# Q and K of fourteen heads by seven products ahead of attention, with V alone filling it

## The diff under test

For heads 0 to 13, Q and K are made ahead of attention in 21 rounds: 7 of Q and 14 of K (7 for each half of the rows), each two heads by 1,024 columns over the whole contraction. A round is seven products of eight matmuls over half the contraction each, on sums and differences of weight blocks and of x blocks that VectorE makes, and with combinations that ScalarE and VectorE make in PSUM. The results go to DRAM (`k_scr`, `q_scr`) and a head's K and Q are loaded back before its steps. Attention is filled by the 48 V blocks that are left, taken out by ScalarE without a bias; V's bias is added by ScalarE behind the division of the head's output (`pool_out`). Heads 14 and 15 are made inside attention as before. The first 16 V blocks come in a changed order. The adding of bo to x moves from attention into the rounds. The score bounds of heads 0 to 13 are made in two batches.

```diff
--- before.py
+++ after.py
...
-V_SEQ = ([(0, b) for b in range(8)] + [(1, b) for b in range(8)]
-         + [(0, b) for b in range(8, 16)] + [(1, b) for b in range(8, 16)]
+V_SEQ = ([(0, b) for b in range(8, 16)] + [(1, b) for b in range(8, 16)]
          + [(c, b) for c in (2, 3) for b in range(16)])
 V_POS = {cb: n for n, cb in enumerate(V_SEQ)}
-V_JOBS = [4, 3, 3, 2, 3, 3, 3, 3, 4, 4, 4, 4, 4, 0, 0, 0]
...
+V_JOBS = [8, 4, 4, 4, 3, 3, 3, 3, 3, 3, 3, 3, 4, 0, 0, 0]
+INIT_ORDER = [4, 5, 6, 7, 0, 1, 2, 3]
+PAIRS = 7
+QR = ([(kind, p, 0) for p in range(PAIRS) for kind in ("q", "k")]
+      + [("k", p, 1) for p in range(PAIRS)])
+NQ = len(QR)
+NORM_COL = {("k", 0): 0, ("k", 1): 16, ("q", 0): 32}
...
+        xraw = [{"11": H[:, o + 8192:o + 12288], "12": H[:, o:o + 4096],
+                 "21": H[:, o + 12288:o + 16384], "22": H[:, o + 4096:o + 8192]}
+                for o in (0, 16384)]
...
+        def q_weights(n, m):
+            b = wq_raw[phys(n)]
+            return {1: wq_two[n % 2][:, 1], 2: wq_two[n % 2][:, 0], 3: b[:, 3], 4: b[:, 1],
+                    5: wq_one(n), 6: b[:, 2], 7: b[:, 0]}[m]
...
+            def store_heads(r):
+                kind, p, own = QR[r]
+                e.wait_ge(aq_out, 2 * r + 2)
+                dst = (q_scr[2 * p:2 * p + 2] if kind == "q" else
+                       k_scr[2 * p:2 * p + 2, :, 1024 * own:1024 * own + 1024])
+                e.dma_start(out=dst.rearrange("h p c -> p h c"),
+                            in_=ost[r % 2].rearrange("p (h c) -> p h c", h=2),
+                            ).then_inc(s_st[r % 2], 16)
+            def load_head(h):
+                e.dma_start(out=kbuf[h], in_=k_scr[h]).then_inc(s_kl[h % 2], 16)
+                e.dma_start(out=qbuf[h % 2], in_=q_scr[h]).then_inc(s_ql[h % 2], 16)
...
+            for r in range(NQ):
+                for i in pieces_of(r):
                     if i >= 2:
                         e.wait_ge(s_xbo[i % 2], 16 * (i // 2))
                     e.dma_start(out=xpiece[i % 2],
                                 in_=xn[half(i // 4, 128), half(i % 4, 512)],
                                 ).then_inc(s_xp[i % 2], 16)
-                if i > 0:
-                    e.wait_ge(d_xbo, i)
-                    e.dma_start(out=xbo_scr[half((i - 1) // 4, 128), half((i - 1) % 4, 512)],
-                                in_=xpiece[(i - 1) % 2]).then_inc(s_xbo[(i - 1) % 2], 16)
+                if r > 0:
+                    store_heads(r - 1)
+                for i in pieces_of(r):
+                    e.wait_ge(d_xbo, i + 1)
+                    e.dma_start(out=xbo_scr[half(i // 4, 128), half(i % 4, 512)],
+                                in_=xpiece[i % 2]).then_inc(s_xbo[i % 2], 16)
+                if r == 17:
+                    e.wait_ge(s_st[0], 16 * 8)
+                    e.wait_ge(s_st[1], 16 * 7)
+                    e.wait_ge(pq_m7, 15)
+                    load_head(0)
+                    load_head(1)
...
+            for n in range(NQ):
+                if n == 1:
+                    e.wait_ge(pe_part, 24)
+                elif n == 2:
+                    e.wait_ge(pe_part, 40)
+                elif n > 2:
+                    e.wait_ge(pq_m7, n - 2)
+                kind, p, _ = QR[n]
+                load(W[:, half(phys(n), 4096)], wpair[p if kind == "q" else PAIRS + p],
+                     s_wu[n % 3])
+                if 2 <= n < 10:
+                    load_x(6 + n)
...
+            def first_v(c, blk, g, fresh, last):
+                t.wait_ge(s_x[g if blk < 4 else 4 + g], 16)
+                t.wait_ge(s_wv1[g] if c else s_wv[g], 16)
+                slabs = wv1_first if c else wv_first
+                for i in range(4 * g, 4 * g + 4):
+                    ins = t.matmul(bank[blk], x_t(blk // 4, i)[:, half(blk % 4, 128)],
+                                   slabs[g][:, half(i % 4, 512)],
+                                   start=(fresh and i == 4 * g), stop=(last and i == 4 * g + 3))
+                if last:
+                    ins.then_inc(pe_part, 1)
...
+            def q_product(r, m):
+                ops = xq_side[QR[r][2]][m]
+                for i in range(8):
+                    ins = t.matmul(qbank(r, BANK_OF[m]), q_weights(r, m)[:, half(i, 128)],
+                                   ops[:, half(i, 512)], start=(m in (3, 4) and i == 0),
+                                   stop=True, skip_group_check=True)
+                return ins
+            def q_m67(r):
+                t.wait_ge(aq_u, r + 1)
+                if r == 0:
+                    t.wait_ge(dq_xs, 5)
+                if r == 14:
+                    t.wait_ge(dq_xs, 10)
+                q_product(r, 6)
+                q_product(r, 7).then_inc(pq_m7, 1)
...
+            for r in range(NQ):
+                if r > 0:
+                    q_m67(r - 1)
+                t.wait_ge(s_wu[r % 3], 16 * (r // 3 + 1))
+                if r < 2:
+                    t.wait_ge(d_v, 10 if r == 0 else 16)
+                else:
+                    t.wait_ge(aq_out, 2 * r - 3)
+                if r in (0, 14):
+                    t.wait_ge(dq_xs, 1 if r == 0 else 6)
+                q_product(r, 4).then_inc(pq_m4, 1)
+                if r == 0:
+                    t.wait_ge(d_v, 11)
+                if r >= 2:
+                    t.wait_ge(aq_out, 2 * r - 2)
+                if r in (0, 14):
+                    t.wait_ge(dq_xs, 2 if r == 0 else 7)
+                q_product(r, 3).then_inc(pq_m3, 1)
+                t.wait_ge(aq_s4, r + 1)
+                t.wait_ge(dq_w, r + 1)
+                q_product(r, 2)
+                if r == 19:
+                    t.wait_ge(aq_out, 2 * r - 1)
+                    all_norms(0, 8, 1, qbank(r - 1, 0))
+                t.wait_ge(dq_t, r + 1)
+                if r in (0, 14):
+                    t.wait_ge(dq_xs, 3 if r == 0 else 8)
+                q_product(r, 1).then_inc(pq_m1, 1)
+                q_product(r, 5).then_inc(pq_m5, 1)
+                if r == 19:
+                    t.wait_ge(d_nprod, 1)
+                if r > 0:
+                    head_norms(r - 1, qbank(r - 1, 0))
+            q_m67(NQ - 1)
...
+            def v_out(c, blk):
+                a.wait_ge(pe_v, V_POS[c, blk] + 1)
+                if c == 3 and blk == 0:
+                    a.wait_ge(pe_av, 64)
+                a.activation(out=v_blk(c, blk), in_=bank[JOB_BANK["v", c, blk]],
+                             func=AF.Copy).then_inc(a_v, 1)
+            def pool_out(h):
+                a.wait_ge(d_norm, h + 1)
+                a.activation(out=pool_a[h], in_=avraw if h < 15 else avraw15,
+                             func=AF.Identity, bias=bv_sb[:, h:h + 1]).then_inc(a_pool, 1)
...
+            def q_s4(r):
+                a.wait_ge(pq_m4, r + 1)
+                if r >= 2:
+                    a.wait_ge(dq_t, r - 1)
+                a.activation(out=s4q[r % 2], in_=qbank(r, 1), func=AF.Copy).then_inc(aq_s4, 1)
+            def q_u(r):
+                a.wait_ge(pq_m1, r + 1)
+                a.activation(out=qbank(r, 3), in_=qbank(r, 0), func=AF.Copy).then_inc(aq_u, 1)
+            def q_c(r):
+                a.wait_ge(pq_m5, r + 1)
+                if r >= 2:
+                    a.wait_ge(dq_f, r - 1)
+                    a.wait_ge(pq_norm, r - 1)
+                a.activation(out=cbuf[r % 2].bitcast(F32), in_=qbank(r, 1, 2),
+                             func=AF.Copy).then_inc(aq_c, 1)
+            def heads_out(r, k):
+                kind, p, _ = QR[r]
+                scale, bias = (qsc, bqs) if kind == "q" else (sinv, bks)
+                hd = 2 * p + k
+                a.wait_ge(dq_f, r + 1)
+                if r >= 2:
+                    a.wait_ge(s_st[r % 2], 16 * (r // 2))
+                a.activation(out=ost[r % 2][:, half(k)], in_=qbank(r, 2 - 2 * k, 2),
+                             func=AF.Identity, scale=scale[:, hd:hd + 1],
+                             bias=bias[:, hd:hd + 1]).then_inc(aq_out, 1)
+            def heads_square(r):
...
-            def v_out(c, blk, b):
-                v.wait_ge(pe_v, V_POS[c, blk] + 1)
-                if c >= 2 and blk == 0:
-                    v.wait_ge(s_bv[c % 2], 32)
-                    v.wait_ge(pe_av, 64 * (c - 1))
-                v.tensor_add(v_blk(c, blk), bank[b], bv_bc[c % 2]).then_inc(d_v, 1)
...
+            def weight_sums(n):
+                b = wq_raw[phys(n)]
+                v.wait_ge(s_wu[n % 3], 16 * (n // 3 + 1))
+                if n >= 2:
+                    v.wait_ge(pq_m5, n - 1)
+                v.tensor_add(wq_two[n % 2], b[:, 2:4], b[:, 1:2].to_broadcast([128, 2, 1024]))
+                v.tensor_add(wq_one(n), b[:, 3], b[:, 0])
                 v.drain()
+                v.tensor_sub(b[:, 0:3:2], b[:, 0:3:2], b[:, 1:4:2]).then_inc(dq_w, 1)
+            def q_sum(r):
+                v.wait_ge(pq_m3, r + 1)
+                v.wait_ge(aq_s4, r + 1)
+                if r >= 2:
+                    v.wait_ge(aq_out, 2 * r - 3)
```

(243 more changed lines are left out.)

387 lines of the change are left out of this document (202 added, 185 removed).

## What the kernel has to compute

```python
# b, s, d = 4, 2048, 2048; h, dh = 16, 128
q = (x @ Wq.T + bq).reshape(b, s, h, dh)
k = (x @ Wk.T + bk).reshape(b, s, h, dh)
v = (x @ Wv.T + bv).reshape(b, s, h, dh)
q = q * cos(rot); k = k * sin(rot)              # rot = helix_rotation by head
scores = einsum("bshd,bthd->bhst", q, k) / sqrt(dh) * spiral_weight[head]
out = einsum("bhst,bthd->bshd", softmax(scores), v).reshape(b, s, d)
x = layernorm(x + out @ Wo.T + bo)
hidden = gelu(x @ proj1.T + proj1_bias)          # d_hidden = 8192
x = layernorm(x + hidden @ proj2.T + proj2_bias)
```

## The kernel as it stood

| | before |
|---|---|
| median of 3 runs (range) | 1738.59 us (1738.54 to 1739.17) |
| span of the profiled execution, slowest core | 1737.1 us |
| cores' spans | 1734.4 to 1737.1 us |
| TensorE matmul busy | 1698.2 us, 98% |
| VectorE busy | 1101.7 us, 63% |
| ScalarE busy | 681.6 us, 39% |
| chain that ended last | TensorE 94%, DMA 2%, ScalarE 1%, VectorE 1% |

### Profiler output for the unedited kernel

The page is one execution under the profiler, slowest core; times in us unless marked ns, Lnnn a source line. Parts: engine busy times, 40 slices in busy tenths (PEclk is TensorE's granted clock), DMA queues, the critical chain, the costliest instruction groups (busy, mean ns, idle before and its releaser), DMA issues.

```text
span 1737.1 us, 26859 instructions; the slowest of 8 cores (1734.4 to 1737.1 us)
## 1 busy us (share of the span) xinstructions
PE 1698.2 (98%) x9557; PEld 917.9 (53%) x9690; DVE 1101.7 (63%) x1315; ACT 681.6 (39%) x767; POOL 171.2 (10%) x216
## 2 busy tenths in 40 slices
PE   6999999999999999998999999999999999999997
PEld 2444444444444444443444485766758485766743
DVE  4525566666555565568876785756657575756757
ACT  0035556555555545567234322223131322223124
POOL 3001000000001001101141200000000000000000
PEclk9999999999999999999999999999999999999999
DMA  9954423233336224429554746465564646455564
GB/s 134 168 101 68 97 67 74 67 74 73 80 73 99 61 58 73 70 45 151 141 211 105 169 74 97 76 95 83 89 95 77 98 74 98 76 95 82 90 98 194
DMA packets 46176, 167.04 MB, mean 96 GB/s; under 512 B 4908, under 2 KB 4960, under 8 KB 42336
## 3 DMA queue, kind: packets, MB, share of 16 engines
q0 software_dynamic: 31504, 115.97, 41.8%
q1 hardware_dynamic: 14544, 49.36, 8.6%
HBM read 251.27 MB, written 23.12 MB: 158 GB/s over the span
## 4 chain that ended last, share of the span: by engine, by line
PE 94%; DMA 2%; issue 1%; DVEq 1%; ACT 1%; DVE 1%; POOL 0%; ACTq 0%; POOLq 0%
PE ps L941 21%; PE ps L947 20%; PE ps L631 12%; PE ps L640 11%; PE ps L635 6%; PE ps L782 6%; PE ps L842 6%; PE ps L920 5%; PE ps L1036 3%; PE ps L811 2%; DMA W<-wvc 1%; DMA H<-wvc 1%; PE ps L908 0%; ACT X L1134 0%; DVEq L1327 0%
## 5 line engine op out<-in xcount | busy, mean ns | idle before, releaser
L1397 DVE TENSOR_TENSOR X<-X 128x1024 f32<-128x1024 f32 x224 | 274.5, 1225 | 243.3 <-ACT X L1134 235.9
L1134 ACT ACTIVATE X<-ps,neg_b 128x1024 bf16<-128x1024 f32 x256 | 284.3, 1112 | 246.6 <-PE ps L842 226.8
L640 PE MATMUL ps<-W,H 128*128 128x512 bf16 x747 | 186.8, 382 | 3.8 <-DMA W<-wvc 2.5
L1199 ACT ACTIVATE ps<-ps 128x512 f32<-128x512 f32 x88 | 51.2, 582 | 300.2 <-PE ps L947 186.4
L782 PE MATMUL ps<-X,H 128*128 128x512 bf16 x506 | 151.0, 379 | 3.5 <-ACT X L1134 2.1
L842 PE MATMUL ps<-X 128*128 128x512 bf16 x470 | 140.6, 379 | 0.7
L635 PE MATMUL ps<-H,W 128*128 128x512 bf16 x502 | 129.2, 379 | 0.4
L631 PE MATMUL ps<-H 128*128 128x512 bf16 x501 | 128.6, 379 | 0.7 <-issue 0.2
L631 PE MATMUL ps<-H,W 128*128 128x512 bf16 x500 | 126.1, 379 | 0.9 <-issue 0.5
L640 PEld LDWEIGHTS ps<-W,H 128*128 128x128 bf16 x768 | 74.5, 99 | 94.3 <-issue 10.4
L1488 DVE TENSOR_TENSOR ps<-ps,H 128x512 f32<-128x512 f32 x88 | 61.5, 699 | 83.0 <-PE ps L941 67.3
(11 more groups left out here) (211 smaller groups left out, 2762.4 us busy)
## 6 DMA issues: line engine op xcount, KB each, us to landing
H<-wu POOLq DMA_DIRECT2D x22, 1024.0 KB, 10.4
W<-wu POOLq DMA_DIRECT2D x20, 1024.0 KB, 10.1
b_bc<-wu POOLq DMA_DIRECT2D x20, 1024.0 KB, 10.6
H<-xtc POOLq DMA_DIRECT2D x16, 512.0 KB, 38.1
W<-wqt POOLq DMA_DIRECT2D x16, 512.0 KB, 7.6
xpieces<-xn SPq DMA_DIRECT2D x32, 256.0 KB, 3.1
xbo_scr<-xpieces SPq DMA_DIRECT2D x32, 256.0 KB, 3.6
H<-xbo_scr SPq DMA_DIRECT2D x8, 1024.0 KB, 6.0
```

The lines of the kernel that those rows point to most:

```text
L640: return t.matmul(bank[b], x_t(blk // 4, i)[:, half(blk % 4, 128)], w[:, half(i % 4, 512)], start=(i == i0), stop=(i == i1 - 1))
L1134: a.activation(out=pbuf[n % 3], in_=pair[turn(h, tc) % 2], func=AF.Exp, bias=neg_b[:, h:h + 1]).then_inc(a_exp, 1)
L1397: v.tensor_add(acc, acc, pbuf[n % 3]).then_inc(d_acc, 1)
```

## Forecast, written ahead of the run

TensorE, busy 98% of the span, was taken to bound attention before the change. 1738.6 - 35 (matmuls saved) + 10 (attention) + 6 (rounds) + 2 (start and added step) gave near 1721 us; predicted 1720, range 1702 to 1740.

## On the chip

Slower: a run takes 5.5% more time than it did.

The changed kernel takes 1834.83 us (1833.36 to 1836.84, 4 runs) where the kernel before takes 1738.61 us: a ratio of 1.0554, 95% interval 1.0538 to 1.0569, 96 us more. The forecast was 1720 us.

What follows compares the result with a forecast made beforehand.

Steps and rivals of the forecast that it cites:

- the price of the rounds: Eight of the 21 rounds, 13.9 us of transfers in 12 us each, lack some 2 us each; 6 us counted.
- The feared way: Queues do not overlap, all 21 rounds wait 2 us more for weights, attention adds exp waits: 1746 us; slower 0.12.
- kept the clock full: In the rounds and attention the granted clock was taken as full and left so, with no time added.
- The saving: 21 rounds of 56 matmuls where 64 were save 168, at 0.21 us each worth 35 us.
- VectorE was to set the pace: In attention heads 4 to 11, VectorE's 24.5 us a head against TensorE's 23.5 costs 8 to 12 us.

## Review

### Why the prediction was wrong

**The main cause is the pieces of x that the change put into the rounds: they cost 89 us, and the kernel is 96 us slower.** A piece is 256 KB of x: SyncE issues its load and its store, and VectorE adds bo to it in between. Before, three of them stood in a head of 46 us; now two stand in each of 16 rounds, and an undisturbed round takes 12.73 us. With their loads, adds and stores left out, the kernel took 1745.5 us instead of 1834.8. Of the 89 us, taken out one after the other, 56 are the adds on VectorE: with only the adds left out and every transfer kept, the kernel took 1778.5 us, and with the adds kept but moved to the end of the round's VectorE work, 1784 us. VectorE takes its work in the order of the program; the adds waited 96.6 us for pieces, and the sum that TensorE needed for a later product of the round stood behind them, 81.8 us of TensorE's waits in 8 stretches. Another 14 us are the same thing on SyncE: the stores of finished heads stood behind its waits for pieces, and with ScalarE issuing these stores, the adds still left out, the time fell from 1778.5 to 1765 us. Of the last 19 us some 9 lie in the rounds, where it stays open what full queues and what the trip of a piece cost, and 5 behind them, where the load of head 0's Q stood behind the last pieces on SyncE: it was issued at 354 us, and at 300 us in the kernel without pieces.

**The step that failed** is the price of the rounds. The prediction divided bytes by the queues' rate, found 13.9 us for a round of 12 in eight rounds, and counted 6 us. For the bytes alone that was not far off: with the adds left out and ScalarE issuing the stores, the 21 rounds' sums took 269.3 us from first to last, 9 us more than without pieces. What the sum had no term for was latency and order. A piece that must be stored, and its buffer loaded again, takes 10.35 + 10.76 us beside the weights, longer than a round, and VectorE and SyncE each had urgent work behind that wait. The sum held 6 us where the trace shows 101 between the first and the last of the rounds' sums.

The Trainium skill, "DMA: Bandwidth & Descriptors", section "Anatomy of one DMA — SWDGE (gpsimd) path", says of the transfer engines that "any semaphore wait happens on the issuing sequencer before dispatch". By that rule a store whose data is ready is held up by an earlier wait of its issuer; the 14 us that came back with ScalarE as the issuer agree. The same page, section "Issuing engines are not separate DMA queues", says that transfers of all issuers run on the same 16 engines, so that another issuer only saves time at the issue. The landing times agree: the K stores issued by ScalarE took 11.1 us to land and those issued by SyncE 13.2, the Q stores 13.6 and 7.5. What came back is the wait ahead of the issue, which is far longer than the issue itself, 0.38 us.

**The feared way was the wrong one.** The slower case was told as rounds that wait for their weights, 2 us each, and exp waits in attention, with an end at 1746 us. TensorE waited 2.3 us for weights in all. The exp waits did come, 18.3 us of them, but the 1746 us held nothing for them: 1738.6 - 35 + 21 x 2 is 1746 already. The prediction also kept the clock full; the granted clock was 0.84 to 0.89 in the disturbed stretches. TensorE stood for some 10 us and then ran at 0.50, the lower level: eight matmuls took 3.57 us instead of 1.89. Taken for all eight waits, this is some 16 of the 101 us, an estimate from one of them.

**The saving was about right.** 168 matmuls fewer were priced at 35 us. Over heads 1 to 12 of the kernel before, 2,560 large matmuls took 567.7 us, 0.222 us each with all that goes with them: 37 us. But an undisturbed round of 56 takes 12.73 us, 0.227 each, which gives back (12.73 - 56 x 0.222) x 21 = 6 us.

**Attention was under-priced, and by the wrong mechanism.** VectorE was to set the pace with 24.5 us a head, for a loss of 8 to 12 us. At 0.222 us the 1,408 matmuls that heads 1 to 12 have left would take 312 us; they took 334.3, a loss of 22. VectorE's busy time was right, but it did not set the pace: from 500 to 800 us it idled 43.7 us ahead of its adds. Its division of a head's output came late and held up ScalarE's new add of V's bias, and the next exp with it. With that add two steps later (and the adds of bo at the end of the round in both kernels) the time fell by 13.6 us and heads 4 to 11 from 27.19 to 25.83 us each. Most of what is left there above TensorE's 24.9 us is its wait for ScalarE's copy of the head's output, 6.0 us over these eight heads.

The account by the two traces: 37 us saved, 22 lost in attention, 111 lost by the end of head 0 (489.2 us instead of 159.6, as before, + 984 more matmuls x 0.222 = 378.1), 1 elsewhere; 97 us, as the spans differ (1834.0 and 1737.1). Without the pieces, the 111 are 17 (head 0 ends at 395.0 us) and the 22 are 25, so the change eats its 37 us even then: the forecast of 1720 us would still have been missed by some 25.

### What to carry to other kernels

Side work with its own transfers should stand, in every in-order engine, behind the work that the critical engine waits for, and if anything waits for it, its whole trip (store, landing, reload) must fit the period with the landing times of the loaded queues, not those of an idle stretch. When a change shortens a stage, price what was moved into it by that trip and by what stands behind it in each queue, and only then by bytes. Where the busy time of a second engine comes within a few per cent of the critical engine's, as VectorE's did here, look at every hand-over between engines in that stretch for slack: one add moved by two steps gave 13.6 us back.

### What had not been expected of the hardware

The same 256 KB pieces needed very different times to make the same trip. Beside a head's store and the next weights their stores let the next load start 8.3 to 13.5 us later, in eight rounds. Behind a long wait it was 2.1 to 4.8 us, in six rounds: in five of these waits the DMA engines were 0.83 to 1.05 busy, and right behind them 0.41 to 0.69. This fits a loss in nearly every second round: a long wait lets the other transfers land before the round after it. The granted clock did not return at once, either. It was 1.00 in the dense rounds without pieces. In one long wait TensorE stopped at 263 us, the clock fell to 0.50 between 266 and 268 us, TensorE began again at 273 us, and the clock was back at 1.00 from 278 us. The rounds that followed a wait and did not wait themselves took 13.4 to 15.6 us instead of 12.73.
